# Three 16-bit matmuls on split operands in the first projections of a hybrid network

### Which function is being tuned?

```python
B, C, H, W = x.shape                          # 8, 128, 32, 32
for s in SHIFTS:                              # 0 and 2
    xs = jnp.roll(x, (-s, -s), axis=(1, 2)) if s > 0 else x
    for idx, (nh, hs, nw, ws) in enumerate(strip_params):   # strips of 4 columns, strips of 4 rows
        xsp = xs[:, idx * sd:(idx + 1) * sd]
        qkv = jnp.einsum('bchw,oc->bohw', xsp, wq)
        q, k, v = (qkv[:, :sd], qkv[:, sd:2 * sd], qkv[:, 2 * sd:])
        lepe = _dwconv3(v, w_lepe, b_lepe)
        ...
x = x + _L0_conv_ref(_gn(x), ...)
```

### Which lines change?

Weights and normalised images are split into a high and a low 16-bit part (weights of values and convolution scaled by 256 first, undone when the result is copied or added), and each matmul becomes three that accumulate: high by high, high by low, low by high. ScalarE writes the high parts and VectorE the low parts. GpSimd, idle in this stage before, writes the strip arrangement and the padded copy of both parts, and adds the bias to X. The taps have a semaphore of their own, which the query, key and value work doesn't wait for.

```diff
--- before.py
+++ after.py
@@ -35,6 +35,7 @@
 HALF = N // 2
 D = 8
 SHIFT = 16.0
+V_SCALE = 2.0 ** 8
 STACK = 3 * D
 ROWS = STACK + 2
 MAX_UNIT = 32768.0
@@ -214,21 +215,28 @@
         wl = chip.buf(ctx, "wl", [C, 2, C])
         taps = chip.buf(ctx, "taps", [C, 2, 9, C])
         wt = chip.buf(ctx, "wt", [C, 3, 9, C])
+        wqk_h, wqk_l = (chip.buf(ctx, n, [C, 4, C], F16) for n in ("wqk_h", "wqk_l"))
+        wv_h, wv_l = (chip.buf(ctx, n, [C, 4, 64], F16) for n in ("wv_h", "wv_l"))
+        wt_h, wt_l = (chip.buf(ctx, n, [C, 3, 9, C], F16) for n in ("wt_h", "wt_l"))
         bl = chip.buf(ctx, "bl", [C, 2])
-        bsum = chip.buf(ctx, "bsum", [C, 1])
+        bsum, unit = chip.buf(ctx, "bsum", [C, 1]), chip.buf(ctx, "unit", [C, 1])
         scratch = chip.buf(ctx, "scratch", [1, 16])
-        xn = chip.buf(ctx, "xn", [C, 2, N + 64])
-        xw = chip.buf(ctx, "xw", [C, 2, N])
-        xp = chip.buf(ctx, "xp", [C, 2, H, W + 2])
+        xn = chip.buf(ctx, "xn", [C, 2, N])
+        xh, xl = (chip.buf(ctx, n, [C, 2, N + 64], F16) for n in ("xh", "xl"))
+        xwh, xwl = (chip.buf(ctx, n, [C, 2, N], F16) for n in ("xwh", "xwl"))
+        xph, xpl = (chip.buf(ctx, n, [C, 2, H, W + 2], F16) for n in ("xph", "xpl"))
         hl = chip.buf(ctx, "hl", [C, 2, 2, N], F16)
         vs = chip.buf(ctx, "vs", [C, 2, HALF])
         qk_ps = chip.psum(ctx, "qk_ps", [C, 2, N])
         v_ps = chip.psum(ctx, "v_ps", [C, 2, HALF])
         l_ps = chip.psum(ctx, "l_ps", [C, N])
-        w_loaded, weights, normed, padded, edge, strips = (chip.sem(s) for s in (
-            "w_loaded", "weights", "normed", "padded", "edge", "strips"))
+        w_loaded, taps_loaded, scaled, w_hi, w_lo, bias_ready, cleared = (chip.sem(s) for s in (
+            "w_loaded", "taps_loaded", "scaled", "w_hi", "w_lo", "bias_ready", "cleared"))
+        normed, x_hi, x_lo, strips, padded, biased = (chip.sem(s) for s in (
+            "normed", "x_hi", "x_lo", "strips", "padded", "biased"))
         qk_ready, hi_done, lo_done = (chip.sem(s) for s in ("qk_ready", "hi_done", "lo_done"))
         v_ready, v_copied, l_ready, l_added = (chip.sem(s) for s in ("v_ready", "v_copied", "l_ready", "l_added"))
+        SPLIT = ((wqk, wqk_h, wqk_l), (wv, wv_h, wv_l), (wt, wt_h, wt_l))
         hl_out = [chip.sem("hl_out") for _ in range(2)]
         v_out = [chip.sem("v_out") for _ in range(2)]
 
@@ -246,7 +254,7 @@
                 for dst, name in ((wqk, "w0_qk"), (wv, "w0_v"), (wl, "w0_lepe"), (bl, "b_lepe")):
                     sp.dma_start(dst[:], dram[name]).then_inc(w_loaded, 16)
                 sp.dma_start(taps[:].rearrange("p s t c -> p (s t c)"),
-                             dram["lepe_taps"].to_broadcast([C, 2 * 9 * C])).then_inc(w_loaded, 16)
+                             dram["lepe_taps"].to_broadcast([C, 2 * 9 * C])).then_inc(taps_loaded, 16)
                 with sp.Fori(0, B) as i:
                     for u in range(U):
                         sp.wait_ge(lo_done, i * U + u + 3)
@@ -260,26 +268,21 @@
 
             @block.vector
             def _(v):
-                grant(nc, scratch, [(lo_done, 2), (v_copied, 2), (l_added, 1),
-                                    (hl_out[0], 64), (hl_out[1], 64), (v_out[0], 16), (v_out[1], 16)])
-                nc.vector.memset(xp[:], 0.0).then_inc(weights, 1)
-                v.wait_ge(w_loaded, 16 * 5)
-                nc.vector.tensor_scalar(wqk[:], wqk[:], SHIFT, None, ALU.mult).then_inc(weights, 1)
-                for s in range(2):
-                    nc.vector.tensor_tensor(wt[:, s], taps[:, s],
-                                            wl[:, s].unsqueeze(1).to_broadcast([C, 9, C]), ALU.mult).then_inc(weights, 1)
-                nc.vector.tensor_tensor(bsum[:], bl[:, 0:1], bl[:, 1:2], ALU.add).then_inc(weights, 1)
-                v.wait_ge(weights, 5)
-                nc.vector.tensor_tensor(wt[:, 2], wt[:, 0], wt[:, 1], ALU.add).then_inc(weights, 1)
-
-                def prepare(i, slot):
-
-                    nc.vector.tensor_scalar(xn[:, slot, 0:N], X[:, i, :], mean_g[:, i, :], rstd_g[:, i, :],
+                def low(n):
+                    whole, hi, lo = SPLIT[n]
+                    v.wait_ge(w_hi, n + 1)
+                    nc.vector.tensor_tensor(lo[:], whole[:], hi[:], ALU.subtract).then_inc(w_lo, 1)
+
+                def normalise(i, slot):
+                    nc.vector.tensor_scalar(xn[:, slot], X[:, i, :], mean_g[:, i, :], rstd_g[:, i, :],
                                             ALU.subtract, ALU.mult).then_inc(normed, 1)
-                    v.wait_ge(normed, i + 1)
-                    nc.vector.tensor_copy(xn[:, slot, N:N + 64], xn[:, slot, 0:64]).then_inc(edge, 1)
-                    nc.vector.tensor_copy(xw[:, slot].rearrange("p (n h w) -> p n h w", n=8, w=4),
-                                          xn[:, slot, 0:N].rearrange("p (h n w) -> p n h w", n=8, w=4)).then_inc(strips, 1)
+
+                def low_parts(i, slot):
+
+                    v.wait_ge(x_hi, i * 2 + 2)
+                    nc.vector.tensor_tensor(xl[:, slot, 0:N], xn[:, slot], xh[:, slot, 0:N], ALU.subtract).then_inc(x_lo, 1)
+                    nc.vector.tensor_tensor(xl[:, slot, N:N + 64], xn[:, slot, 0:64], xh[:, slot, 0:64],
+                                            ALU.subtract).then_inc(x_lo, 1)
 
                 def image(i, slot, last):
                     for u in range(U):
@@ -287,69 +290,125 @@
                         nc.vector.tensor_tensor(hl[:, u % 2, 1], qk_ps[:, u % 2], hl[:, u % 2, 0],
                                                 ALU.subtract).then_inc(lo_done, 1)
                         if u == 0 and not last:
-                            prepare(i + 1, 1 - slot)
+                            normalise(i + 1, 1 - slot)
+                        if u == 1 and not last:
+                            low_parts(i + 1, 1 - slot)
                     v.wait_ge(l_ready, i + 1)
-                    nc.vector.scalar_tensor_tensor(X[:, i, :], l_ps[:], bsum[:], X[:, i, :],
-                                                   ALU.add, ALU.add).then_inc(l_added, 1)
-
-                prepare(0, 0)
+                    v.wait_ge(biased, i + 1)
+                    nc.vector.scalar_tensor_tensor(X[:, i, :], l_ps[:], 1 / V_SCALE, X[:, i, :],
+                                                   ALU.mult, ALU.add).then_inc(l_added, 1)
+
+                grant(nc, scratch, [(lo_done, 2), (v_copied, 2), (l_added, 1),
+                                    (hl_out[0], 64), (hl_out[1], 64), (v_out[0], 16), (v_out[1], 16)])
+                nc.vector.memset(unit[:], 1.0).then_inc(cleared, 1)
+                normalise(0, 0)
+                v.wait_ge(w_loaded, 16 * 4)
+                nc.vector.tensor_scalar(wqk[:], wqk[:], SHIFT, None, ALU.mult).then_inc(scaled, 1)
+                nc.vector.tensor_scalar(wv[:], wv[:], V_SCALE, None, ALU.mult).then_inc(scaled, 1)
+                nc.vector.tensor_scalar(wl[:], wl[:], V_SCALE, None, ALU.mult).then_inc(scaled, 1)
+                nc.vector.tensor_tensor(bsum[:], bl[:, 0:1], bl[:, 1:2], ALU.add).then_inc(bias_ready, 1)
+                low_parts(0, 0)
+                low(0)
+                low(1)
+                v.wait_ge(scaled, 3)
+                v.wait_ge(taps_loaded, 16)
+                for s in range(2):
+                    nc.vector.tensor_tensor(wt[:, s], taps[:, s],
+                                            wl[:, s].unsqueeze(1).to_broadcast([C, 9, C]), ALU.mult).then_inc(scaled, 1)
+                v.wait_ge(scaled, 5)
+                nc.vector.tensor_tensor(wt[:, 2], wt[:, 0], wt[:, 1], ALU.add).then_inc(scaled, 1)
+                low(2)
                 images(v, image)
 
             @block.scalar
             def _(act):
-                act.wait_ge(weights, 1)
-
-                def pad(i, slot):
+                def high(n, needs):
+                    whole, hi, _ = SPLIT[n]
+                    act.wait_ge(scaled, needs)
+                    nc.scalar.copy(hi[:], whole[:]).then_inc(w_hi, 1)
+
+                def high_parts(i, slot):
+
                     act.wait_ge(normed, i + 1)
-                    nc.scalar.copy(xp[:, slot, :, 1:W + 1],
-                                   xn[:, slot, 0:N].rearrange("p (h w) -> p h w", h=H)).then_inc(padded, 1)
+                    nc.scalar.copy(xh[:, slot, 0:N], xn[:, slot]).then_inc(x_hi, 1)
+                    nc.scalar.copy(xh[:, slot, N:N + 64], xn[:, slot, 0:64]).then_inc(x_hi, 1)
 
                 def image(i, slot, last):
                     for u in range(U):
                         act.wait_ge(qk_ready, i * U + u + 1)
                         act.wait_ge(hl_out[u % 2], i * 128 + (u // 2 * 64 + 64))
                         nc.scalar.copy(hl[:, u % 2, 0], qk_ps[:, u % 2]).then_inc(hi_done, 1)
+                        if u == 1 and not last:
+                            high_parts(i + 1, 1 - slot)
                         act.wait_ge(v_ready, i * U + u + 1)
```

(74 more changed lines are left out.)

### What did one profiled run look like?

One profiled execution on the slowest core, in us unless ns is written; L12 is line 12 of the kernel. 1 busy time (PEld: TensorE's weight loads), 2 busy tenths in 40 slices (PEclk: granted clock), 3 DMA queues, 4 the chain that ended last, 5 costly groups with the idle time before them and its releaser, 6 DMA issues. The chain is left out here.

```text
span 3779.4 us, 76248 instructions
## 1 busy us (share of the span) xinstructions
PE 3357.9 (89%) x28911; PEld 1543.7 (41%) x28911; DVE 2716.3 (72%) x4436; ACT 2102.3 (56%) x2668; POOL 1049.9 (28%) x948
## 2 busy tenths in 40 slices
PE   6998888466699999999999999769987959999999
PEld 4664555224322222222222222443366734444444
DVE  3227988465499999999999999234458557777776
ACT  1224888512148787777777777524332335555555
POOL 0001656500000000000000000014400058888887
PEclk9998999878779999999999999869998869999999
DMA  5444666200500001001000100014400132332320
GB/s 154 133 125 107 144 140 142 55 0 3 189 15 21 23 17 28 23 16 29 17 22 17 28 23 5 21 59 152 151 1 0 46 98 87 91 97 84 103 83 28
DMA packets 133919, 243.60 MB, mean 64 GB/s; under 512 B 34984, under 2 KB 47440, under 8 KB 133136
## 3 DMA queue, kind: packets, MB, share of 16 engines
q1 hardware_dynamic: 125968, 221.96, 20.9%
q0 software_dynamic: 7680, 17.84, 1.9%
HBM read 167.36 MB, written 56.62 MB: 59 GB/s over the span
## 5 line engine op out<-in xcount | busy, mean ns | idle before, releaser
L1111 DVE TENSOR_REDUCE mxv<-mx_ps 128x1 f32<-128x512 f32 x2048 | 1256.2, 682 | 60.4 <-PE mx_ps L965 59.9
L1086 ACT ACTIVATE PT<-st_ps 128x1024 f32<-128x1024 f32 x1024 | 998.5, 1021 | 269.6 <-PE st_ps L978 265.0
L995 PE MATMUL o_ps<-PT,VA 128*32 128x256 f32 x8192 | 657.2, 392 | 3.9 <-ACT OR L1070 1.5
L2060 POOL TENSOR_TENSOR hg<-u,gb 128x512 f32<-128x512 f32 x352 | 580.3, 1654 | 129.0 <-DVE u L2021 100.0
L965 PE MATMUL mx_ps<-KS,QS 24*128 24x512 f16 x2048 | 581.6, 393 | 36.4 <-DVE mxv L1111 19.7
L978 PE MATMUL st_ps<-QS,KS 26*128 26x512 f16 x2048 | 399.1, 387 | 0.0
L2021 DVE TENSOR_TENSOR u<-h_ps,s 128x512 f32<-128x512 f32 x352 | 243.0, 690 | 188.2 <-ACT s L1982 184.5
L1982 ACT ACTIVATE s<-h_ps 128x512 f32<-128x512 f32 x352 | 210.0, 596 | 283.1 <-PE h_ps L1937 283.1
L661 DVE TENSOR_REDUCE mxv<-mx_ps 128x4 f32<-128x512 f32 x512 | 321.7, 683 | 40.4 <-PE mx_ps L529 35.6
L366 POOL TENSOR_TENSOR mt<-nm,less 128x16 f32<-128x16 f32 x64 | 13.8, 216 | 1066.8 <-DVE nm L1116 1066.8
L637 ACT ACTIVATE PT<-st_ps 128x1024 f32<-128x1024 f32 x256 | 261.8, 1027 | 57.6 <-PE st_ps L545 51.9
(11 more groups left out here) (240 smaller groups left out, 4654.1 us busy)
## 6 DMA issues: line engine op xcount, KB each, us to landing
gb<-g SPq DMA_DIRECT2D x64, 512.0 KB
gb<-g SPq DMA_DIRECT2D x32, 1024.0 KB, 5.5
QK<-qk SPq DMA_DIRECT2D x128, 192.0 KB
qk<-hl SPq DMA_DIRECT2D x80, 256.0 KB
gb<-g SPq DMA_DIRECT2D x64, 192.0 KB, 5.4
qk<-hl SPq DMA_DIRECT2D x64, 128.0 KB
v<-vs SPq DMA_DIRECT2D x32, 256.0 KB
VS<-v POOLq DMA_DIRECT2D x32, 256.0 KB, 5.8
```

The costliest lines, as they stand in the source:

```text
L995: mm = nc.tensor.matmul(o_ps[32 * j:32 * j + 32, at], VA[:, g // 2 % 2, kt, j, :], PT[:, n % 2, j, at], start=(kt == 0 and half == 0), sto ...
L1086: nc.scalar.activation(PT[:, n % 2, 2 * a:2 * a + 2], st_ps[:, a], ACT.Exp, scale=1.0 / SHIFT ** 2).then_inc(st_free[a], 1)
L1111: nc.vector.tensor_reduce(mxv[:, g % 2, j, t, half:half + 1], mx_ps[:, slot], AX.X, ALU.max).then_inc(mx_free, 1)
L2060: nc.gpsimd.tensor_tensor(hg[:, n % HG_SLOTS], u[:, n % H_SLOTS], gb[:, s, tile], ALU.mult).then_inc(gated, 1)
```

### How fast was the old version?

| | before |
|---|---|
| median of 3 runs | 3793.66 us (3785.23 to 3795.68) |
| the profiled execution: its time, its span | 3781.18 us, 3779.4 us |
| mean granted TensorE clock | 0.937 of full speed |
| TensorE (PE) busy | 3357.9 us, 89% |
| VectorE (DVE) busy | 2716.3 us, 72% |
| ScalarE (ACT) busy | 2102.3 us, 56% |
| GpSimd (POOL) busy | 1049.9 us, 28% |
| first and last matmul of the stage that changes | about 34 us and 300 us |

### Did it help?

The kernel now needs 2.4% less time.

The changed kernel takes 3698.69 us (median of 4 runs, 3696.66 to 3700.94) against 3789.44 us before (4 runs, 3778.69 to 3795.68): the ratio is 0.9764, 95% interval 0.975 to 0.9778, about 91 us faster. The prediction was 3738 us, with 3718 us as the lower end of its range.

A forecast was written before the change was run, and what follows sets the result against it. TensorE was taken to bound the stage between first normalisation and first attention: an image falls from 31.1 to 24.4 us, eight save 54 us, and with the start the sum is -56 us, giving 3738 us, range 3718 to 3764 us.

The forecast's parts named there:

- the convolution before: Convolution of one image in the kernel before: 17.1 us of a 31.1 us image, forecast to become 13.9 us.
- the start: Start of the stage: first matmul no longer waits for the taps, worth perhaps 4 us, partly lost to splitting weights.
- the price of a small 16-bit matmul: Small matmuls in units and convolution: priced by weight load, 0.117 us in 32 bits, estimated half, 0.055 us, in 16.
- a quarter on the long matmuls: Matmuls of 512 columns: three 16-bit ones at 0.65 us replace a 32-bit one at 0.86 us, saving a quarter.
- GpSimd, VectorE, ScalarE and the stores stay behind TensorE: Per image: GpSimd about 11 us beside TensorE, VectorE and ScalarE far from 24, stores in the convolution's shadow.
- given back in part: Start of the stage: splitting the convolution's weights takes back part of the perhaps 4 us gained by not awaiting taps.

### Why was the prediction wrong: right mechanism, three terms of the sum mis-sized?

The forecast was 3738 us, from 54 us saved on TensorE in eight images; the kernel takes 3698.69 us, ratio 0.9764 (0.975 to 0.9778). The main cause of the measured outcome: in this stage TensorE's issue of matmuls is the path, before and after, and three 16-bit matmuls take it less time than one 32-bit one, a quarter less for the long ones (0.65 us for 0.86 us) and 60% less for those of the values (0.70 us for the 1.73 us of a unit's eight). An image went from 32.5 us to 20.5 us, seven of them gave 84 us, the first one 3 us.

| us per image | forecast before | forecast after | measured before | measured after |
|---|---|---|---|---|
| four units | 14.0 | 10.5 | 14.0 | 8.0 |
| convolution | 17.1 | 13.9 | 18.5 | 12.5 |
| sum | 31.1 | 24.4 | 32.5 | 20.5 |

The sum closes: 56 us forecast, 8 x 5.3 = 42 us more from the images (31 us by the small matmuls, 11 us by the convolution before, both below), and 11 us less at the start give 87 us, and the stage's end moved by 87.3 us. The error at the start went the other way from the first two and hid part of them: without it the forecast would have been 11 us further off.

**Step that failed: the price of a small 16-bit matmul.** The prediction read 0.117 us for a 32-bit load from the length of merged records (starts give 0.108 us) and took half of it, 0.055 us, for each of the 96 value matmuls and 54 short convolution matmuls of an image. The trace of the changed kernel has 64 columns every 0.029 us, so the units were put 96 x 0.026 = 2.5 us too high, and the convolution 1.4 us too high: 54 x 0.030 = 1.6 us by its short ones, which start every 0.025 us, less 0.2 us by which its long ones had been put too low. Eight images make 31 us of it. What sets the price was shown by cutting the value matmuls in two, so that the columns stay and the loads double. In 32 bits a group grew from 1.73 to 3.50 us at a granted clock of 1.00, 0.108 and 0.109 us for each record, whether it had 64 or 32 columns: a small 32-bit record pays for its load. In 16 bits it grew from 0.70 to 1.21 us and the kernel by 16 us, with 0.025 us for each matmul of 32 columns against 0.029 us with 64; the latter is close to the 64 / 2.4 = 27 ns that I estimate for its columns at the full clock. So a 16-bit load takes at most 0.025 us of TensorE's time; whether it is the load that sets these 0.025 us stays open.

The Trainium skill bears on this. Its page "TensorE: Matmul & The Clock Gate", section "LDWEIGHTS (loading the stationary operand)", gives a load as its columns divided by 1.2, in ns, which is 107 ns for 128; the 32-bit records at 108 ns agree, the 16-bit ones do not. The section "Weight-path perf modes — Fast Weight Load (FWL) and DoubleRow" says that a faster load is on by itself with 128 columns of a type that isn't FP32, and puts it at about twice as fast, measured. By that half, which makes a load 54 ns as an estimate from the page's two figures, an image would have stayed where the forecast had it. Here the whole interval of a 16-bit matmul of 32 columns, load included, is 25 ns, under a quarter of 107 ns. The measurement decides.

**Step that failed: the convolution before.** It was read as 17.1 us from the first row of a timeline (149.76 to 166.90) that began at the cut of the window, and held 69 of the 72 records: the merged record had started earlier. A cut with both ends inside gives 18.5 us (115.89 to 134.37), and an image every 32.5 us. That hid 1.4 us an image, 11 us in all. With the convolution alone back in 32 bits the last image ended 47.3 us later (50 us by the kernels' times), which is eight times 5.9 us: 18.5 against 12.5 us, not 17.1 against 13.9.

**Right: a quarter on the long matmuls.** The forecast had 0.86 us for a 32-bit one of 512 columns and 3 x 0.216 us for its three successors; the rows after the change show starts 0.215 us apart. The long ones are not the larger part of a unit's gain: with only the value matmuls back in 32 bits, which have 64 columns, the group is 1.74 us against 0.70 us (119.51 to 121.25), an image 24.6 us, the last image ends 31.6 us later, and the kernel takes 33 us more. The expectation of that run, 38 us, had used the length of the merged record, 1.89 us, which overlaps the next one; starts give 33 us.

**Right: GpSimd, VectorE, ScalarE and the stores stay behind TensorE.** GpSimd was put at 11 us an image and takes 10.4; VectorE takes 9.9, ScalarE 7.2, of 20.5. The DMA engines are busy 0.48 of the units and 0.90 of the convolution, and TensorE waits in no image after the first. That the moves between engines gain nothing but an earlier start was shown by making them alone, all matmuls in 32 bits: 3778.9 us, ratio 0.9976 (0.9962 to 0.999), 9.5 us less than before. An image still took 32.5 us, the first matmul came 6.6 us earlier, and the last image ended 7.3 us earlier.

**Step that failed: the start.** Forecast was 4 us earlier, "given back in part" by splitting the convolution's weights, 2 us in the sum. The first matmul of the stage did come 3.0 us earlier (31.38 us against 34.42), but the first image then took as long as before and lost all its 12 us, so that it ended 3 us earlier where 12 us and the forecast's 2 us would have made 14. The split of the weights was on the path, and cost 11 us and not a part of 4: after two units TensorE stood still for 11.0 us, for VectorE's low part of the first unit.

```profile
48.01 0.61 PE L386 MATMUL qk_ps<-xwh,wqk_h 128*128 128x512 f16 x1 [10.99 <-DVE hl L290]
```

VectorE was making the convolution's split weights in front of it, waiting for ScalarE's high part of them, and slower than before:

```profile
30.95 6.00 DVE L316 TENSOR_TENSOR wt<-taps,wl 128x1152 f32<-128x1152 f32 x2
...
36.99 2.93 DVE L319 TENSOR_TENSOR wt<-wt 128x1152 f32<-128x1152 f32 x1
39.95 3.07 ACT L328 CAST wt_h<-wt 128x3456 f16<-128x3456 f32 x1 [14.04 <-DVE wt L319]
...
43.06 3.76 DVE L274 TENSOR_TENSOR wt_l<-wt,wt_h 128x3456 f16<-128x3456 f32 x1 [3.14 <-ACT wt_h L328]
```

After the halt the granted clock was 0.56 from 48 to 52 us, and the third unit took 3.68 us where it takes 1.99 us in a later image, 1.7 us more.

The two products took 3.0 us each beside GpSimd's copies, against 1.35 us before. With strips and padded copies written by VectorE and ScalarE instead, the two took 2.61 us together, TensorE's halt fell from 11.0 to 7.2 us, the first image ended at 60.93 us and the kernel took 3689.21 us. So GpSimd's writing of these copies cost 5.6 us by the trace, 8.5 us by the kernels' times, and gained nothing: without it an image still took 20.5 us and TensorE waited in none after the first. What a later place for the split of the convolution's weights would give wasn't tried.

### What carries over to other kernels?

Price a stream of small matmuls by the distances between their starts, and see what a reload costs in their type: here 128 columns of 32-bit stationary operand cost 0.108 us for each of two records, while in 16 bits a load and up to 64 columns together cost 0.025 to 0.029 us, so three 16-bit products beat one 32-bit one by far more than the quarter that long ones give. Before taking a duration from a timeline, see that both ends lie inside the window, and take it over several periods (first and last addition to X, divided by seven) rather than over one. And don't give an idle GpSimd the copies of engines that have time to spare: here it slowed VectorE beside it. Last, see what stands in front of the first piece of work in each engine's program: the split weights, needed only by the convolution, held up the second half of the first image's units.

### What did the runs show of the hardware that was not expected?

**TensorE's granted clock fell though the engine never rested.** With the 32-bit value matmuls cut to 32 columns, the clock was 1.00 in the second image's first value group; from the third image on it was 0.91 over the first value group and 0.50, the lower level of 1.2 GHz, over the third and fourth. Before it fell, TensorE had been busy throughout, in the value groups with loads the whole time (3.80 us of 3.80). It came back during the convolution (0.86 over its stretch). An image went from 32.5 to 54.6 us, 22.1 us more, of which the extra loads at the full clock are 4 x 1.77 = 7.1 us, so the lowered clock took the larger part, 15 us. With 64 columns in 32 bits, in the kernel before, the clock was 1.00 from 60 to 200 us, and so it was with 32 columns in 16 bits, where the loads were as close together as the matmuls. What in the 32-bit stream of 32 columns lowers it wasn't separated. The Trainium skill's page "TensorE: Matmul & The Clock Gate", section "HAM oscillation — how this bites in real kernels", lays a falling clock to gaps in which TensorE waits for data. The changed kernel's first image agrees, with 0.56 from 48 to 52 us after 11.0 us without a matmul; with the 32-bit matmuls cut in two the clock fell without such a gap.

**VectorE and GpSimd held each other up for whole passes.** In the changed kernel VectorE's subtraction of 64 columns took 1915 ns beside GpSimd and, with the copies taken off GpSimd, 218 ns:

```profile
133.54 1.23 DVE L283 TENSOR_TENSOR xl<-xn,xh 128x1024 f16<-128x1024 f32 x1
133.58 2.93 POOL L425 TENSOR_TENSOR xwh<-xh,unit 128x1024 f16<-128x1024 f16 x1 [9.97 <-ACT xh L334]
...
134.68 1.92 DVE L284 TENSOR_TENSOR xl<-xn,xh 128x64 f16<-128x64 f32 x1
```

The small subtraction, with two inputs in SBUF, ends at 136.60 us, just after GpSimd's strip pass at 136.51 us. The pass in turn lasts longer beside the subtraction of 1024 columns that had begun before it: 2874 ns on average, where GpSimd's other copies took 1918 to 2034 ns. Nor was it only two-input work: once VectorE wrote the strips itself, its copy of 1024 elements took 2116 ns when GpSimd's bias addition had started, 417 ns when it hadn't. The Trainium skill's "GPSIMD Engine Reference", section "1. Specifications", lists GpSimd's SBUF interfaces as shared with VectorE, with contention for VectorE instructions in a 2-port mode or with two SBUF inputs. The subtractions agree with it; whether the copy ran in a 2-port mode no run here shows.
